# Sorting edges on TensorE: one-hot as the stationary operand of placing, both value halves streamed, placing steps spaced closer

**Profiler page.** How to read it: one execution, slowest core, us unless ns; L and a number is a source line. 1 busy time by engine, 2 the same in 40 slices (tenths; PEclk the granted TensorE clock), 3 DMA queues, 4 the chain that set the end, 5 groups by cost and what they waited for, 6 DMA issues and landing times. The chain is left out here.

```text
span 5892.6 us, 77904 instructions
## 1 busy us (share of the span) xinstructions
PE 2677.1 (45%) x19417; PEld 2123.3 (36%) x19417; DVE 3041.4 (52%) x8517; ACT 2094.0 (36%) x6025; POOL 3229.3 (55%) x3339
## 2 busy tenths in 40 slices
PE   5435434445344354343347444444444444444442
PEld 3324323323233233233234333433434434334442
DVE  7536445345355364364235555555555555555557
ACT  3233333433333333343345333333333333333333
POOL 3464464464554644654634655556556555555564
PEclk8556556556565565565557666666666666666666
DMA  2232232232322322322322333333333333333333
GB/s 78 64 82 54 68 80 56 73 75 52 82 59 62 87 55 61 86 59 66 89 61 63 103 100 105 103 99 106 101 103 105 101 104 103 101 106 102 100 106 64
DMA packets 245445, 489.70 MB, mean 83 GB/s; under 512 B 73156, under 2 KB 155197, under 8 KB 245022
## 3 DMA queue, kind: packets, MB, share of 16 engines
q0 software_dynamic: 153968, 371.50, 24.8%
q1 hardware_dynamic: 90350, 112.89, 7.1%
q10 hardware_dynamic: 704, 0.33, 0.0%
HBM read 468.15 MB, written 56.11 MB: 89 GB/s over the span
## 5 line engine op out<-in xcount | busy, mean ns | idle before, releaser
L533 POOL DMA_INDIRECT got<-hk_table,dst x1563 | 1564.8, 1001 | 1335.4 <-PE bank L1007 729.4
L1517 POOL DMA_INDIRECT kv<-kv_table,dst_i x1611 | 1527.2, 948 | 1054.1 <-DVE wv_s L1558 602.4
L765 DVE TENSOR_TENSOR acc<-acc,bank 128x129 f32 x2187 | 635.1, 290 | 1200.1 <-remote 549.7
L1005 PE MATMUL bank<-got,oh 128*128 x2187 | 618.2, 288 | 1299.3 <-DVE acc L765 665.5
L1678 PE MATMUL bank<-wv_s,oh_f 128*128 128x136 f32 x3222 | 809.2, 386 | 620.5 <-issue 613.7
L1576 DVE TENSOR_TENSOR acc<-acc,bank 128x136 f32 x1611 | 468.2, 291 | 1125.4 <-remote 1044.0
L1678 PEld LDWEIGHTS bank<-wv_s,oh_f 128*128 128x128 f32 x3222 | 666.3, 274 | 722.8 <-issue 716.6
L1108 ACT ACTIVATE oh<-away 128x384 bf16<-128x384 bf16 x733 | 384.4, 524 | 1387.2 <-remote 816.0
L1668 PE MATMUL bank<-q,ohT 128*128 x4833 | 513.5, 268 | 749.3 <-issue 374.1
L1005 PEld LDWEIGHTS bank<-got,oh 128*128 128x128 bf16 x2187 | 283.7, 130 | 1485.6 <-issue 1131.6
L1102 ACT ACTIVATE away<-iota,negx 128x128 bf16<-128x128 f32 x2187 | 709.5, 388 | 0.0
(11 more groups left out here) (223 smaller groups left out, 3373.7 us busy)
## 6 DMA issues: line engine op xcount, KB each, us to landing
lane_r<-lane_of_slot SPq DMA_DIRECT2D x269, 192.0 KB
slots_by_bin<-sorted_chunk SPq DMA_DIRECT2D x637, 61.0 KB
kv<-kv_table,dst_i POOLq DMA_INDIRECT x1611
got<-hk_table,dst POOLq DMA_INDIRECT x1563
kv_table<-qkv SPq DMA_DIRECT2D x12, 512.0 KB, 2.9
hk_table<-hk POOLq DMA_DIRECT2D x6, 772.0 KB, 5.5
out<-o SPq DMA_DIRECT2D x12, 256.0 KB
xs<-in_x SPq DMA_DIRECT2D x3, 768.0 KB, 9.3
```

The costliest lines, as they stand in the source:

```text
L533: g.indirect_dma_start(out=got[:, (tile0[k] + t) % RING0, :], out_offset=None, in_=hk_d, in_offset=bass.IndirectOffsetOnAxis(dst0[:, k % 2 ...
L765: v.tensor_tensor(out=o, in0=o, in1=total0(u)[:, i * W0:(i + 1) * W0], op=ALU.add)\
L1005: t.matmul(o, w, low, start=True, stop=False)
L1517: g.indirect_dma_start(out=kv[:, r, i, :], out_offset=None, in_=kv_d, in_offset=bass.IndirectOffsetOnAxis(dst_i[:, t:t + 1], 0))\
```

**Timings so far.**

| what | value |
|---|---|
| median of three runs | 5880.53 us |
| profiled execution, its own time | 5894.33 us |
| its span | 5892.6 us |
| busy PE, PEld | 2677.1 us, 2123.3 us |
| busy DVE | 3041.4 us |
| busy ACT | 2094.0 us |
| busy POOL | 3229.3 us |
| `vv` of chunk 0 and of chunk 12 (L656) | at 126.9 us and at 2810.8 us |
| `vv` of two chunks that follow each other | at 1721.5 us and at 1947.8 us |

**Reference program.**

```python
edge_index = jnp.stack([src, dst])
h = jnp.maximum(_layernorm(x, axis=-1), 0.0)
# layer 0
row = jnp.concatenate([edge_index[0], self_idx])
col = jnp.concatenate([edge_index[1], self_idx])
msg = x[col] * ew[:, None]
sums = jax.ops.segment_sum(msg, row, num_segments=n)
...
# layer 1
src = node_embeds[rows]
tgt = node_embeds[cols]
...
att = jnp.einsum('ehd,ehd->eh', q, k) / jnp.sqrt(jnp.float32(HEAD_DIM))
...
out = jax.ops.segment_sum(weighted_v, rows, num_segments=num_nodes)
```

**Change tried.**

`val` is laid out tile by tile with its 256 columns together, so its innermost loop runs over `j` (16) and no longer over the tiles of a step (6); one operand is broadcast in that loop, the other read with a stride of a row of `oh_j`. `place` makes one matmul of 256 columns for each tile, with `oh_t` as weights, in place of two of 128 columns with `val` as weights. The result is therefore transposed: `keep` reads `vv`, and the row numbers read the transposed bank, one stage later. Steps are placed at groups 1 + 4i//3 (before: 1 + 3i//2), and the stages after them begin at group 29 (before: 32).

```diff
-        val = table("val", [2, 2 * BLK, JS, PB], FP16)
+        val = table("val", [2, PB, 2 * BLK, JS], FP16)
...
-        step_at = lambda g, n: [i for i in range(n) if 1 + 3 * i // 2 == g]
-        stage_at = lambda n, j: 1 + 3 * n // 2 + 2 * j
+        step_at = lambda g, n: [i for i in range(n) if 1 + 4 * i // 3 == g]
+        stage_at = lambda n, j: 1 + 4 * n // 3 + 2 * j
...
-                    shape = [P, 2 * BLK, JS, b - a]
+                    shape = [P, 2 * BLK, b - a, JS]
                     v.tensor_tensor(
-                        out=val[:, q % 2, :, :, 0:b - a],
-                        in0=pw[:, :, :, a:b].rearrange("p l w t -> p (l w) t").unsqueeze(2).to_broadcast(shape),
-                        in1=oh_j[:, :, a:b].unsqueeze(1).to_broadcast(shape), op=ALU.mult).then_inc(s_val, 1)
+                        out=val[:, q % 2, 0:b - a, :, :].rearrange("p t l j -> p l t j"),
+                        in0=pw[:, :, :, a:b].rearrange("p l w t -> p (l w) t").unsqueeze(3).to_broadcast(shape),
+                        in1=oh_j[:, :, a:b].rearrange("p j t -> p t j").unsqueeze(1).to_broadcast(shape),
+                        op=ALU.mult).then_inc(s_val, 1)
...
-                    v.wait_ge(s_v, k + 1)
-                    c.inc(v.tensor_copy(v_i[:, :], vv[:, :]))
+
+                def destinations(k):
+                    v.wait_ge(s_vt, k + 1)
+                    c.inc(v.tensor_copy(v_i[:, :], bank[2][:, 256:256 + P]))
...
                     for j in range(b - a):
-                        for l in range(2):
-                            ins = t.matmul(bank[4][:, l * P:(l + 1) * P],
-                                           val[:, q % 2, l * BLK:(l + 1) * BLK, :, j].rearrange("p w j -> p (w j)"),
-                                           oh_t[:, q % 2, j, :], start=(a == j == l == 0),
-                                           stop=(b == tiles_of(k) and j == b - a - 1 and l == 1))
+                        ins = t.matmul(bank[4][:, 0:2 * P], oh_t[:, q % 2, j, :],
+                                       val[:, q % 2, j, :, :].rearrange("p w j -> p (w j)"),
+                                       start=(a == j == 0), stop=(b == tiles_of(k) and j == b - a - 1))
...
                 def keep(k):
-                    a.wait_ge(s_vt, k + 1)
+                    a.wait_ge(s_v, k + 1)
...
                     a.activation(vT[:, k, :].rearrange("p (j w) -> p w j", w=BLK),
-                                 bank[2][:, 256:256 + P].rearrange("p (w j) -> p w j", j=JS), ACT.Copy).then_inc(s_vTs, 1)
+                                 vv[:, :].rearrange("p (w j) -> p w j", j=JS), ACT.Copy).then_inc(s_vTs, 1)
```

More of the change, by code:

```diff
@@ L850, in _ @@
                 slots(0)
+                destinations(0)
                 incidences(0)
@@ L891, in _ @@
                             slots(k)
+                        if n and g == stage_at(n, 1):
+                            destinations(k)
                         if n and g == stage_at(n, 2):
```

**After the run.** Slower: a run takes 7.9% more time than it did.

The kernel after takes 6337.52 us (median of 8 runs, 6326.49 to 6356.74) against 5879.08 us before (8 runs): a ratio of 1.0789, 95% interval 1.077 to 1.0807. It is 458 us slower. The profiled executions of the two kernels took 6335.28 and 5894.33 us and so lie 441 us apart.

What follows compares the result with a forecast made beforehand. VectorE, fullest engine in each turn's first 114 us, was taken to bound the kernel: 13 us lost less 4 us for TensorE, 9 us in each of twelve turns, so 5880 + 105 = 5985 us, 8 in 10 between 5870 and 6080.

Steps and rivals of the forecast that it cites:

- VectorE is the fullest engine of the placing part: First 114 us of each 223.7 us turn: VectorE busy 24.69 and 55.91 us, 71%, against 67.0 us of TensorE.
- At that rate it takes about 1.75 us, 0.80 us more in each of 269 steps: `val` on VectorE, at the per-element rate of `oh_t`: 17 us more in a full turn, 214 us in all.
- twelve times 9 us is 108 us, and 105 were added: Whole kernel: 9 us lost in each of twelve turns, 108 us, yet summed as 5880 + 105 = 5985 us.
- I count 13 of the 17 us as lost: Placing part of a turn: VectorE's idle 33 us of 114 absorb some added work; 13 of 17 us lost.
- Nearly nothing in chunk 0: Chunk 0, outside the twelve turns: the change adds nearly nothing to the time there.
- Give back 4 us for TensorE: Placing matmuls, 1.48 us a step: six of twice the columns take 0.2 us off a step, 4 us a turn.
- The closer steps pack the same VectorE work into fewer groups: Placing part: also leaves more groups to the stretch where VectorE is 29% busy; no size given.
- A microsecond or so off the path: Stage moved behind the transpose: costs about a microsecond off the path, as the ring holds back gathers until later groups.
- The way to the other side: TensorE's sequencer: 244 fewer matmuls and loads a turn remove a 10 us stop; near 5790 us; chance of faster 0.20.

**Why the prediction was wrong.**

The main cause of the measured outcome is the time of `val` on VectorE, 3.06 us in place of 0.97 in each of 256 full steps, 535 us in all, in the part of a turn where VectorE was already the fullest engine. The greater part of it comes from reading the one-hot `oh_j` in steps of 244 bytes: with that one-hot stored so that it is read in steps of one element, and nothing else changed, the kernel falls from 6337.5 to 6051.7 us, which is 286 of the 458 us. A second cause is the closer spacing of the placing steps, 67 us when it is put alone into the kernel before. With the contiguous one-hot and the old spacing the kernel is at 5996.8 us. Its last 120.5 us go with the broadcast operand in the innermost loop (`val` at 1.78 us), the new matmul form and the later stage, and no run separates these.

The loss can be laid out along one path, each step a run: kernel before 5876.3; with the new `val`, matmul form and stages, but a contiguous one-hot and the old spacing 5996.8 (+120); with the one-hot read in long steps 6265.4 (+269); with the closer steps 6337.5 (+72). In the other order the steps are: kernel before 5876.3; with the closer steps 5943.0 (+67); with the new `val`, matmul form and stages, but a contiguous one-hot 6051.7 (+109); with the long steps 6337.5 (+286).

Point by point:

- The prediction said slower, since VectorE is the fullest engine of the placing part and the change adds work to it. The side and that mechanism were right. TensorE's idle time before placing that ends with `val` went from 45.0 to 270.9 us, and plain VectorE work added to the placing steps of the kernel before, 505 us of it and nothing else, cost 308 us (6176.1 in place of 5868.6 us).
- The term that failed, and that puts the result outside the range of 5870 to 6080 us, is "At that rate it takes about 1.75 us, 0.80 us more in each of 269 steps". The prediction names the strided operand beside the broadcast one, but gives it no price. It took the rate of `oh_t`, whose operand is broadcast in the innermost loop, for both operands of the new `val`. For the broadcast that rate was right, to 2%: with the long steps gone, `val` measured 1.78 us. For the read in steps of 244 bytes it was not: 1.91 ns an element, 2.09 us more a step. The price was in the trace before. The rows below are from the kernel before (VectorE groups by line and shape, 1000 to 3200 us). `pos`, a reduction that reads SBUF in steps of 488 bytes, has 2919 ns for 1586 elements, 1.84 ns each with all overhead; the two `posg` rows read PSUM:

```profile
L606 DVE TENSOR_REDUCE posg<-bank 128x122 f32<-128x488 f32 x73 | 48.3, 661 | 75.5 <-remote 65.4 <-PE bank L948 10.0
L613 DVE TENSOR_REDUCE pos<-posg 128x122 f32<-128x1586 f32 x7 | 20.4, 2919 | 0.2
...
L606 DVE TENSOR_REDUCE posg<-bank 128x100 f32<-128x400 f32 x12 | 6.8, 568 | 6.1 <-remote 6.1
...
L613 DVE TENSOR_REDUCE pos<-posg 128x100 f32<-128x1300 f32 x1 | 2.4, 2437 | 0.0
```

  The smaller form of `pos` took 2437 ns for 1300 elements, so each further element takes 1.69 ns. At that rate, as an estimate, the new `val` comes to about 2.75 us (155 ns and 1536 times 1.69) and the sum to some 460 us of VectorE work. `pos` is a reduction in fp32 and `val` a product in fp16; a long step in SBUF is what they share.
- With the one-hot contiguous and all else of the change in place, `val` has the time that was forecast, and the kernel took 6051.7 us: inside the range, 67 us over the forecast of 5985. That it comes so near is partly luck. Two terms of the sum were wrong the same way, nothing for the closer spacing (67 us measured) and 48 us given back for TensorE (nothing measured). VectorE's added work costing less than was counted made up for part of it. The sum also has a slip: twelve times 9 us is 108 us, and 105 were added.
- The Trainium skill, "Advanced Engine Details and Errata", section "SBUF Cachelines", has SBUF in lines of 16 bytes, at full performance only with at least two hits on a line and a penalty when each access goes to another line. Steps of 244 bytes go to another line every time; the trace agrees, 1.91 ns against 1.06 ns an element.
- The Trainium skill, "VectorE: DVE Perf Modes", section "Mode 2×_1P", has two results a cycle only for 16-bit operands in steps of one element. The trace agrees: `val` took 0.95 us while both operands ran over neighbouring tiles, 1.78 us with one of them broadcast there.
- "I count 13 of the 17 us as lost" of the added VectorE work, three quarters, lies between the shares that the runs show. The plain work added to the kernel before cost 0.61 us a microsecond, and the 327 us of the long steps (3581.4 less 3254.5) cost 286, 0.87. The 213 us that the contiguous version adds cost at most 109 us beside the closer spacing, 0.51. As an estimate from the first two, 540 us cost 330 to 470 us. "Nearly nothing in chunk 0" failed: its `vv` came 39.1 us later, against 21 steps of 2.09 us, 44 us. In that chunk nearly the whole price is paid.
- "Give back 4 us for TensorE" a turn failed: there was nothing to give back. Where the granted clock is 0.50 of full speed (1.2 GHz), a full step takes TensorE 1.48 us with twelve matmuls of 128 columns (before, at 1614.53 us) and 1.49 us with six of 256 (after, at 1902.48 us). Where it is 1.00 (2.4 GHz), both take 0.83 us (at 1627.05 and at 1906.65 us). The 1.48 us that the prediction took off from is a step at the lower clock. In the whole kernel the placing matmuls are busy 335.0 us before and 351.8 us after, the way the granted clock differs, 0.63 and 0.59 in the two placing parts read.
- The 120.5 us left with the contiguous one-hot and the old spacing are about what 213 us of extra VectorE work (3254.5 less 3041.4) would cost at 0.61 us each, 130 us. But the turns of that kernel do not bear this out. Over nine turns its placing part is as long as before, 126.1 us, so that VectorE's 18 us more a turn fit into its waits there; the rest of the turn, where VectorE has only one `val` to make, is 7.3 us longer (109.8 against 102.5 us). The kernel with plain VectorE work alone has 103.6 us there. The later stage and the new matmul form are what it lacks, and no run tries either alone.
- "The closer steps pack the same VectorE work into fewer groups" was given no price. Put alone into the kernel before they cost 67 us: over nine turns the placing part got 13.7 us shorter and the rest of the turn 16.8 us longer.
- "A microsecond or so off the path" for the later stage is not borne out in its size: over twelve turns of the kernel after the row numbers are made 14.0 to 17.7 us after `vv`, against 0.6 us before. What that costs is open. With `val` computed as before and all else of the change, the kernel took 107 us more than before; 67 of them are the closer spacing, so the later stage, the new form and the slower streaming of that kernel have 40 us between them. There the rest of a turn is as long as with the closer spacing alone (119.0 and 119.3 us).
- The way to the other side, TensorE's sequencer freed by fewer instructions, did not come: TensorE's idle time before the first matmul of a cut grew from 1299.3 to 1549.6 us, and the part of it put down to "issue" from 486.5 to 504.5 us.

**What to carry to other kernels.**

A new layout moves the cost to whoever writes or reads it: before a tile is turned for TensorE, take each operand of the VectorE instruction that fills it and look at its innermost step. One element, broadcast and a long step have three rates here (0.95, 1.78 and 3.06 us for the same 1536 results), and a row with the same kind of step, even of another operation, gives a better price than a row without that step: `pos` would have given 2.75 us. In a turn with a fixed order, packing one kind of step closer need not be a gain: here the groups that it left over cost more where they landed than was saved. And a stretch is best read over many turns, as the single turns of these kernels differ by 10 us.

**What the runs showed of the hardware that was not expected.**

- A VectorE product that reads SBUF in steps of 244 bytes takes 1.91 ns an element, slower than one with a broadcast operand (1.06 ns) and not equal to it. The reduction from PSUM above reads in long steps too, 488 bytes, and takes 1.06 ns an element (661 less 568 ns for 88 elements). So in these rows the price is seen on SBUF reads alone, though the rows differ in more than the memory.
- TensorE streams 256 columns that lie 12 bytes apart in 373 ns a matmul on average (583.0 us for 1564), side by side in 225 ns (351.8 us), at granted clocks of 0.605 and 0.60.
- GpSimd's gathers take longer beside the slow `val`: 1123 ns on average in the kernel after, 1001 ns before, 1021 ns with plain VectorE work added, 1022 ns with the contiguous one-hot. In the placing part of the turn read they take 1.51 us each on average (57.28 us for 38) against 1.07 us (50.47 for 47). The median is as before, 948 and 949 ns: a few are long, up to 3.60 us, against 1.70 us before. Whether this costs time by itself stays open. It does not explain why the kernel with the long steps and the old spacing is 89 us slower than the one with plain work added, at about the same VectorE time (3577.7 and 3546.3 us): their placing parts are 144.0 and 145.0 us, and the difference lies in the rest of a turn, 112.0 and 103.6 us.
- Why a group in the later part of a turn takes over 4 us (before, 102.5 us on average for 25 groups) with every engine under two thirds busy also stays open. GpSimd is fuller there than its busy share of 66% says: each gather of 0.95 us is followed by 0.30 us in which it counts as idle, and in the 109 us read (1721 to 1830 us) it waited for others for only 16.5 us. TensorE stands still there for over 10 us at a time, as for the 11.27 us of "issue" before 1759.30 us in the kernel before; no run here takes such a stop away.
